# A graph-and-attention layer on one core: ScalarE copies the queries out of PSUM, and VectorE shifts them five tiles at a time

**Profiler page.** How to read it: one execution, slowest core, us unless ns; L and a number is a source line. 1 busy time by engine, 2 the same in 40 slices (tenths; PEclk the granted TensorE clock), 3 DMA queues, 4 the chain that set the end, 5 groups by cost and what they waited for, 6 DMA issues and landing times. The chain is left out here.

```text
span 1887.4 us, 26047 instructions
## 1 busy us (share of the span) xinstructions
PE 1578.7 (84%) x8843; PEld 1286.2 (68%) x8843; DVE 1338.3 (71%) x3104; ACT 941.9 (50%) x2482; POOL 1160.4 (61%) x874
## 2 busy tenths in 40 slices
PE   2897865999987599998765999997666999579999
PEld 1344454999844489996444999964456999459998
DVE  6876876767689776775897577679874765667813
ACT  0114523666655266574532656655334777238543
POOL 0325774778888677787786678888853877340100
PEclk9898977999989799998988999998887999789999
DMA  6566463555585645557555455585695555310002
GB/s 138 142 190 168 133 167 97 153 160 158 164 205 144 174 132 160 159 160 198 146 152 146 124 157 155 161 210 143 164 211 150 140 155 169 92 44 1 1 1 69
DMA packets 209507, 263.78 MB, mean 140 GB/s; under 512 B 119557, under 2 KB 158313, under 8 KB 209376
## 3 DMA queue, kind: packets, MB, share of 16 engines
q0 software_dynamic: 148128, 164.73, 34.2%
q1 hardware_dynamic: 61248, 97.40, 18.6%
HBM read 190.42 MB, written 70.70 MB: 138 GB/s over the span
## 5 line engine op out<-in xcount | busy, mean ns | idle before, releaser
L497 POOL DMA_INDIRECT QWB<-q_tab,dst_i x400 | 543.3, 1358 | 190.8 <-issue 113.0
L504 POOL DMA_INDIRECT KV<-kv_tab,src_i x400 | 533.9, 1335 | 176.8 <-issue 118.2
L1297 PE MATMUL bank<-hT,w_big 128*128 128x125 f32 x4000 | 471.3, 276 | 0.0
L1297 PEld LDWEIGHTS bank<-hT,w_big 128*128 128x128 f32 x4000 | 461.2, 193 | 0.3
L1306 PE MATMUL bank<-w_down,hg 128*125 128x256 f32 x2000 | 454.4, 380 | 0.0
L1306 PEld LDWEIGHTS bank<-w_down,hg 128*125 128x125 f32 x2000 | 367.5, 188 | 50.9
L1098 ACT ACTIVATE hg<-bank,b_mix 128x125 f32<-128x125 f32 x800 | 226.7, 373 | 69.8 <-PE bank L1297 69.2
L1344 PE MATMUL bank<-w_qkv,hT 128*125 128x512 f32 x400 | 202.3, 631 | 0.0
L1087 ACT ACTIVATE hT<-bank,ln 128x125 f32<-128x125 f32 x200 | 90.2, 451 | 158.5 <-PE bank L1281 155.8
L758 DVE SCALAR_TENSOR_TENSOR S<-S,same 125x264 f32<-125x264 f32 x320 | 158.7, 496 | 11.3
L1339 PE MATMUL bank<-w_qkv,hT 128*125 128x256 f32 x400 | 113.7, 409 | 61.3 <-DVE qe L804 32.5
(11 more groups left out here) (226 smaller groups left out, 2133.5 us busy)
## 6 DMA issues: line engine op xcount, KB each, us to landing
log<-S SPq DMA_DIRECT2D x80, 595.0 KB
QWB<-q_tab,dst_i POOLq DMA_INDIRECT x400, 4.3
KV<-kv_tab,src_i POOLq DMA_INDIRECT x400, 5.5
log<-S SPq DMA_DIRECT2D x80, 69.1 KB
w_big<-in_L_mix_W SPq DMA_DIRECT2D x4, 1024.0 KB, 9.4
w_down<-in_L_mix_W SPq DMA_DIRECT2D x4, 1024.0 KB, 17.2
kv_tab<-kvs SPq DMA_DIRECT2D x5, 577.5 KB
xm<-in_x SPq DMA_DIRECT2D x5, 560.0 KB
```

The source lines that it names most:

```text
L497: gp.indirect_dma_start(out=Q[:, b % 2, t, :], out_offset=None, in_=q_tab, in_offset=bass.IndirectOffsetOnAxis(ap=dst_i[:, b * T + t:b * T ...
L504: gp.indirect_dma_start(out=KV[:, b % 2, t, :], out_offset=None, in_=kv_tab, in_offset=bass.IndirectOffsetOnAxis(ap=src_i[:, b * T + t:b * ...
L1297: ins = mm(psH(i, half)[:, k, :], w_big[:, c, (4 * half + k) * 128:(4 * half + k + 1) * 128], columns_in[:, c, :], start=(c == 0), stop=(c ...
```

**Starting point.**

- time, median of 3 runs: 1888.54 us (1887.93 to 1890.55)
- profiled execution: time, span: 1889.11 us, 1887.4 us
- TensorE matmuls busy: 1578.7 us (84%)
- VectorE busy: 1338.3 us (71%)
- ScalarE busy: 941.9 us (50%)
- GpSimd busy: 1160.4 us (61%)
- mean granted TensorE clock: 0.927 of full speed

**Reference program.**

```python
def _linear_attn(x, Wq, Wk, Wv, Wo, bo):
    scale = DH ** (-0.25)
    q = jax.nn.softmax(split(x @ Wq) * scale, axis=-1)
    k = jax.nn.softmax(split(x @ Wk) * scale, axis=-2)
    v = split(x @ Wv)
    context = jnp.einsum('bhnd,bhne->bhde', k, v)
    out = jnp.einsum('bhnd,bhde->bhne', q, context)
    return out @ Wo + bo
...
for i in range(DEPTH):
    h = _layernorm(x, ln1_g[i], ln1_b[i])
    x = x + _linear_attn(h, Wq[i], Wk[i], Wv[i], Wo[i], bo[i])
    h = _layernorm(x, ln2_g[i], ln2_b[i])
    x = x + (gelu(h @ W1[i] + b1[i]) @ W2[i] + b2[i])
```

**Modification.** ScalarE copies each tile's queries from the bank to SBUF, and that copy, no longer VectorE's difference, frees the bank. VectorE takes the maximum and the difference for five tiles at a time, in SBUF, at the first tile of the next group, and for the last group behind the last chunk of keys. ScalarE's exponential of a group moves to the second tile of the next group (for the last group behind the keys' exponentials), and VectorE's normalising from the second tile of the next group to its fourth.

```diff
--- before.py
+++ after.py
@@ -314,7 +314,8 @@
         e_prod, e_q_used, e_kv_used, e_logit = sem("products_ready"), sem("queries_used"), sem("keys_and_values_used"), sem("logits_ready")
         e_exp, e_state, e_scat = sem("weights_ready"), sem("sums_ready"), [sem(f"sums_stored{k}") for k in range(2)]
 
-        q_done, kv_done, kv_read, qsub, qexp = sem("queries_done"), sem("keys_values_done"), sem("keys_values_read"), sem("q_shifted"), sem("q_exponentiated")
+        q_done, kv_done, q_read, kv_read, qsub, qexp = (sem("queries_done"), sem("keys_values_done"), sem("queries_read"), sem("keys_values_read"),
+                                                        sem("q_shifted_by_group"), sem("q_exponentiated"))
         q_norm = sem("queries_normalised")
         km_col, km_t, km_dg, km_b, km_ok = sem("kmax_columns"), sem("kmax_transposed"), sem("kmax_diagonal"), sem("kmax_spread"), sem("kmax_read")
         kd, ek_ok = sem("k_shifted"), sem("k_exponentiated")
@@ -778,6 +779,12 @@
                 if between:
                     between()
 
+            def shifted_queries(L, g):
+                v.wait_ge(q_read, L * NT + g * G + G)
+                rows = group(qe, g).rearrange("p j (h d) -> p (j h) d", d=DH)
+                link(nc.vector.tensor_reduce(out=s40[:, :], in_=rows, axis=AX.X, op=ALU.max))
+                nc.vector.tensor_tensor(rows, rows, s40[:, :].unsqueeze(2).to_broadcast([P, G * HEADS, DH]), ALU.subtract).then_inc(qsub, 1)
+
             def query_sums(L, g):
                 v.wait_ge(qexp, L * NG + g + 1)
                 rows = group(qe, g).rearrange("p j (h d) -> p (j h) d", d=DH)
@@ -798,16 +805,12 @@
 
                 for i in range(NT):
                     g, j = i // G, i % G
-                    ps = psQ(i).rearrange("p (h d) -> p h d", d=DH)
-                    v.wait_ge(q_done, L * NT + i + 1)
-                    link(nc.vector.tensor_reduce(out=mx8[:, j, :], in_=ps, axis=AX.X, op=ALU.max))
-                    nc.vector.tensor_tensor(qe[:, i, :].rearrange("p (h d) -> p h d", d=DH), ps,
-                                            mx8[:, j, :].unsqueeze(2).to_broadcast([P, HEADS, DH]), ALU.subtract).then_inc(qsub, 1)
-
                     if i:
                         n_max = largest_key(i - 1, n_max)
+                    if g and j == 0:
+                        shifted_queries(L, g - 1)
                     edges(EDGES["a", L, i])
-                    if g and j == 1:
+                    if g and j == 3:
                         query_sums(L, g - 1)
                 n_max = largest_key(NT - 1, n_max)
                 need(n_max)
@@ -827,6 +830,7 @@
                                             ALU.subtract).then_inc(kd, 1)
                     i += n
                     edges(EDGES["k", L, x])
+                shifted_queries(L, NG - 1)
 
                 v.wait_ge(ctx_done, L + 1)
                 for c in range(C):
@@ -1140,6 +1144,10 @@
                     act.wait_ge(ln2_ok, L * NG + i // G + 1)
                     normalised(i, xm[:, i, :], 1, ("f", L, i - G) if i >= G else ("a", L, i + NT - G))
 
+                def query_weights(L, g):
+                    act.wait_ge(qsub, L * NG + g + 1)
+                    nc.scalar.activation(group(qe, g), group(qe, g), ACT.Exp, scale=MIX_SCALE).then_inc(qexp, 1)
+
                 for i in range(G):
                     a_rows(i)
                 turned(("a", L, 0), gain1, shift1)
@@ -1148,13 +1156,14 @@
                     g, j = i // G, i % G
                     if i + 1 < NT:
                         turned(("a", L, i + 1), gain1, shift1)
+                    act.wait_ge(q_done, L * NT + i + 1)
+                    nc.scalar.activation(qe[:, i, :], psQ(i), ACT.Copy).then_inc(q_read, 1)
                     act.wait_ge(kv_done, L * NT + i + 1)
                     nc.scalar.activation(chunks[:, i, :, 0:128], psKV(i).rearrange("p (c f) -> p c f", c=4), ACT.Copy).then_inc(kv_read, 1)
                     if i + G < NT:
                         a_rows(i + G)
-                    if j == G - 1:
-                        act.wait_ge(qsub, L * NT + i + 1)
-                        nc.scalar.activation(group(qe, g), group(qe, g), ACT.Exp, scale=MIX_SCALE).then_inc(qexp, 1)
+                    if g and j == 1:
+                        query_weights(L, g - 1)
                     if i:
                         edge_weights(EDGES["a", L, i - 1])
                 edge_weights(EDGES["a", L, NT - 1])
@@ -1165,6 +1174,7 @@
                     nc.scalar.activation(keys_of[:, i:i + n, :, :], keys_of[:, i:i + n, :, :], ACT.Exp, scale=MIX_SCALE).then_inc(ek_ok, 1)
                     edge_weights(EDGES["k", L, x])
                     i += n
+                query_weights(L, NG - 1)
                 turned(("q", L, 0))
                 for i in range(AHEAD):
                     turned(("q", L, i + 1))
@@ -1334,7 +1344,7 @@
                         turn_rows(w_a(L, i + 1), ("a", L, i + 1))
                     columns_in = turned(("a", L, i))
                     if i >= 2:
-                        pe.wait_ge(qsub, L * NT + i - 1)
+                        pe.wait_ge(q_read, L * NT + i - 1)
                     for c in range(C):
                         ins = mm(psQ(i), columns_in[:, c, :], w_qkv[:, c, 0:HID], start=(c == 0), stop=(c == C - 1))
                     ins.then_inc(q_done, 1)
@@ -1353,7 +1363,8 @@
                 pe.wait_ge(km_dg, L + 1)
                 mm(psX[0:P, 256:512], ones[:, 0:P], dg[:, :, :].rearrange("p c n -> p (c n)"), start=True, stop=True).then_inc(km_b, 1)
 
-                pe.wait_ge(qsub, L * NT + NT)
+                pe.wait_ge(q_read, L * NT + NT)
+
                 i = 0
                 for x, n in enumerate(CHUNKS):
                     pe.wait_ge(ek_ok, L * len(CHUNKS) + x + 1)
```

**Predicted.** VectorE was taken to bound the projections: 8.1 us per layer off the stage, 1.3 back for the fifth group, net 6.8, 27 us in four layers, of which three quarters, 20 us, were counted: 1868 us, range 1854 to 1884.

**Outcome.** Change in run time: -0.38%.

The changed kernel takes 1882.44 us (median of 7 runs, 1878.47 to 1885.13) against 1890.21 us for the kernel before in the same sessions: a ratio of 0.9962, 95% interval 0.9947 to 0.9977. That is 7.8 us less, where 20 were forecast. One of the seven executions of the kernel before was a slow one, at 2014.65 us; it counts in the median and not in the ratio.

The account below looks back on a forecast made before the run.

Parts of the forecast that it names:

- VectorE sets the pace in the projections: Layer 1's projections, 570 to 595 us: VectorE busy 24.00 of 25 us, TensorE 20.20, so VectorE's work sets the time.
- It loses 8.1 us per layer: Projection stage: 20.0 us of VectorE's bank reads go per layer, 11.9 us for four groups come in their place.
- The new term: VectorE in the projections: one maximum and one difference over 125x1280 per five tiles, 2.97 us per group.
- The old one: VectorE in the projections: two reads of the bank per tile removed, 0.80 us per tile, 20.0 us per layer.
- I count three quarters, for layer 0, light tiles and gathers: Whole kernel: 20 of 27 us expected, given few edge batches in layer 0, light tiles waiting for products, and gathers.
- light tiles: Projections: a light tile now leaves VectorE waiting for the next product; no size of its own.
- the rival: GpSimd paces the stage: 8.1 us become gather waits, 1.3 us per layer are added; about 1894 us; slower given 0.07.
- 2.97 - 1.64 = 1.3 us: Behind the last chunk of keys: the fifth group's 2.97 us, less VectorE's idle 1.64, cost 1.3 us per layer.
- TensorE's bank is freed by a copy that doesn't queue behind an edge batch: Projections: ScalarE's copy frees the bank without queueing behind edge batches; TensorE had waited 9.8 us for VectorE; gain unsized.
- ScalarE's copy off the path: Projections: ScalarE's added copy per tile was judged off the path, as it mostly waits for a tile's products; no size.

**Why the forecast had the direction and missed the size.**

The forecast was 20 us less; measured were 7.8 (ratio 0.9962, 0.9947 to 0.9977). The measured 1882.44 us lie inside the range given, 1854 to 1884, near its end.

**The main cause of the outcome.** The change gains 22.5 us in the four projection stages, because VectorE, which binds them, has 26.8 us less work there (344.8 us busy before, 318.0 after). Between the two profiled executions 15.4 us came back, and the largest known part is the fifth group's: its maximum and difference, 2.92 us per layer, were put in front of the reciprocal that TensorE waits for. With these moved into the attention stage, and ScalarE's exponential of the group with them, the kernel took 1874.47 us, 8.0 less: the stretch from the keys' maximum to the reciprocal fell from 88.1 to 81.6 us, what it had been before the change, and the one from there to the first attention tile from 27.6 to 25.0. Of these sums 1.6 us are layer 1's, where the context ran faster again, and are not shown to be the group's doing.

**The whole account against the forecast.** The forecast took 4 x 8.1 = 32.4 us off the stages, put 5.3 back for the fifth group, and cut the 27 left to 20. The two profiled executions show 22.5 off the stages; 4.9 back in layers 0, 2 and 3, where TensorE waited for the fifth group; 3.6 between the reciprocal and the first attention tile; 1.6 ahead of the reciprocal in layer 1, where TensorE itself was slower; 3.5 in attention and feed-forward; and 1.9 outside the layers. That leaves 7.1. The first is 1.8 us less than three quarters of its term, the second 0.9 us more than three quarters of its own. The other 10.6 us stand in places for which the forecast had no term.

**"VectorE sets the pace in the projections": right.** With ScalarE's copy and the changed order but VectorE going tile by tile, its busy time in the stages was 346.3 us, 1.5 more than with the queries read from the bank, and the kernel took 0.9991 of the time before (0.9973 to 1.001), stages 395.9 us; with the batching and the fifth group behind the keys they took 376.8.

**"It loses 8.1 us per layer", of the stage: mis-sized, 5.6 on average.** The new term was exact, 2.92 us per group against 2.97. The old one was too large in effect: taking out the 0.80 us per tile also takes away what the keys' maximum was overlapped with. Two key maxima in a row, each needing the one before, hold VectorE for 0.86 us, where each had held it for 0.33 behind a query difference. So VectorE's work fell by 6.7 us per layer. Another 1.1 us per layer went into waits. Three quarters of 8.1 would be 6.1.

**"I count three quarters, for layer 0, light tiles and gathers": the discount was near the truth for the stages (22.5 of 32.4 us), its reasons only in part, so that it came near by luck as much as by reason.** It was to cover layer 0, light tiles and gathers. Layer 0 gained 6.9 us, more than layers 1 (5.0) and 3 (1.5). Gathers do take something in layer 3, where VectorE's wait for one grew from 4.2 to 8.6 us. But with the gathers of keys and values left out of both kernels from the third batch on, the stages still differed by 22.9 us: layer 3 gained 4.6 instead of 1.5, layers 0 and 2 together 2.5 less. So gathers moved the gain between layers and didn't make its sum smaller. The same runs answer the rival, in which GpSimd paces the stage and the time ends at 1894 us: it falls.

**The fifth group brings "2.97 - 1.64 = 1.3 us" per layer back: the step that failed, for what stands behind the wait.** The wait itself was sized well. The group's 2.92 us met an idle time of VectorE of 1.00 us in layers 0 and 2 and of 1.64 in layer 3, and the reciprocal came 1.8, 1.8 and 1.2 us later. In layer 1 it came 1.6 later, but for another reason: the last 60 matmuls of the context took 8.61 us, partly at a granted clock of 0.50, where the same took 6.97 in layer 2, and VectorE waited 0.36 us for them. What the sum left out is what a longer wait does to TensorE behind it. In layer 2, TensorE's idle time ahead of the context's transposes grew from 1.03 to 2.86 us, the granted clock of the stretch from the reciprocal to the first attention tile was 0.57 instead of 1.00, the four matmuls with the output weights took 2.08 us instead of 1.13, and the stretch 7.9 instead of 5.8. The granted clock over these four matmuls was 0.50, the lower of the two levels, 1.2 and 2.4 GHz. The Trainium skill, "TensorE: Matmul & The Clock Gate", section "What's actually happening", says that the clock is throttled by default and released by how busy the engine has recently been; the trace agrees, in that the lower clock came after the longer idle time. The same stretch over all kernels and layers tells the same: with 1.03 us of idle time ahead of the transposes it took 5.7 to 6.9 us, at a mean clock of 0.76 to 1.00 (25 stretches), and with 2.21 to 2.86 us it took 6.8 to 8.0, at 0.56 to 0.80 (7 stretches). The longer stretch cost 3.6 us in the four layers with all gathers and 4.2 with half of them. ScalarE's exponential of the fifth group, which fell into the stretch too, isn't the reason: it did in layer 1 as well, where the idle time was 1.03 us, the clock 1.00 and the stretch 5.7. The idle time ahead is not all that counts, since layer 1 went to 0.80 and 6.8 us at the same 1.03 when the fifth group was moved away; what else does is not shown. In all, the move was worth 8.0 us, where the forecast had 5.3 for the group.

**"TensorE's bank is freed by a copy that doesn't queue behind an edge batch", and ScalarE's copy off the path: wrong as said.** ScalarE does its instructions in the kernel's order too, and in it waits for VectorE's logits and for the group's difference. With the copy alone, the kernel was slower: 1905.44 us, 1.0076 of before (1.0049 to 1.0104), stages 413.3 against 399.3. ScalarE waited for a difference ahead of the exponential, and behind it stood the next transposed tile, for which TensorE waited, and the next copy, for which VectorE waited. With the exponential moved to the second tile of the next group, and the normalising to the fourth, all of it came back (395.9), and the order without the copy gave about the same (396.3). What the copy did bring is that TensorE no longer waits for VectorE's difference: in the changed kernel TensorE's waits ahead of the query products were 43.0 us in the four stages, all for ScalarE, where they had been 61.1, of which 32.5 for VectorE. In the changed kernel TensorE's longest wait in layer 1's projections is 5.0 us, now for ScalarE, which stood behind the difference (1.60 us) and the logits (2.59 us); the granted clock in the 2.3 us after it is 0.50. The timeline of the changed kernel, layer 1, and the busy time by stretch behind the wait (granted clock third from the right):

```profile
574.42 1.27 ACT L1149 ACTIVATE qe<-qe 125x1280 f32<-125x1280 f32 x1 [1.60 <-DVE qe L786]
...
578.28 0.22 ACT L1118 ACTIVATE L<-M 125x8 f32<-125x8 f32 x1 [2.59 <-DVE E L730]
...
579.68 2.07 PE L1349 MATMUL bank<-w_qkv,hT 128*125 128x256 f32 x4 [4.97 <-ACT hT L1092]
...
584.74 1.03 PE L1349 MATMUL bank<-w_qkv,hT 128*125 128x256 f32 x4
```

```profile
579.68:582.00 2.32, 2.32 (x5) 1.81 (x6) 1.58 (x3) 2.10 (x6) 1.95 (x2) 0.50 0.51 146
```

The bracket to read first is the one of 4.97: TensorE idle for that long, then 2.07 us for the matmuls that take 1.03 one tile further on.

**What stays open.** Attention and feed-forward took 3.5 us more in the changed kernel, and 1.4 with half of the gathers, but 4.4 more than before also with the fifth group moved, so that group is not shown to be their cause. VectorE's waits for gathers in the whole kernel grew from 46 to 57 us. That a shorter projection stage leaves the gathers less time ahead of the feed-forward would fit both, and is argued, not shown; and the profiled execution of the kernel with the order alone, at a ratio of 0.999 to the kernel before, has 6.1 us more there too, so that chance would do as well. The slower context in layer 1 is also unexplained: with the copy alone, and with copy and order, layer 3 had the same 22.4 us from the keys' maximum to the reciprocal, without a fifth group in front of it. The 1.9 us outside the layers are less than the executions of one kernel differ by.

**What to carry to other kernels.**

When work is batched, look where the last batch lands: here 2.92 us per layer in front of an instruction that TensorE waits for cost 8 us of a gain of 22, and a place four tiles into the attention stage cost about 1 us in four layers (attention and feed-forward 962.4 us against 961.5). When a bank is handed from one reader to another, count what that engine waits for ahead of its read: the copy by itself made this kernel slower (ratio 1.0076), and it took a changed order of instructions to make it harmless (0.9991). And size what is removed by how its neighbours run without it, since a short instruction overlapped with it may get longer.

**What the runs showed of the hardware that was not expected.**

A lengthening of TensorE's idle time by less than 2 us (1.03 to 2.86) went with a fall of the granted clock from 1.00 to 0.57 in the 7.9 us that followed, and nearly doubled the time of the matmuls there (1.13 to 2.08 us). Over all kernels the same stretch never took more than 6.9 us with 1.03 us of idle time ahead of it, and 6.8 to 8.0 us with 2.21 or more. Two 125x256 maxima on VectorE, the second of which needs the first, hold it for 0.86 us, against 0.33 us for one that the next instruction doesn't need.
